# Three routed layers in one stage each: slot table by matrix products, rows gathered instead of scattered, bias as a product per tile

## The diff under test

One stage per routed layer.

Norm, routing and loop of a routed layer become one stage, and the weight loads are issued by SyncE inside it, four experts ahead, with one signal for each expert. No sorted copy of the rows is made. The normalised rows and their weights are stored once in token order; a table that holds the token number of every slot is made by products of one-hot matrices (which lane, which tile, which token) on TensorE; and GpSimd gathers each tile's rows from DRAM by that table, three tiles ahead in a ring of four. Empty slots point to a row of zeros. Ranks and bases are one accumulated group of products instead of 16 additions on VectorE. The second bias is no longer added to the residual in the routing stage: it is split into three bfloat16 parts, and one product per tile adds it to the tile's result. The hidden banks, result banks and transposition banks are doubled, and ScalarE takes a tile's function and its weighting one after the other. In the first layer GpSimd adds the joined sum to the residual, behind the split of the bias.

```diff
-ROW = D + EXPERTS + 1
+ROW = D + EXPERTS
-SEND_AHEAD = 3
+RING = 4
...
-class Routing:
...
-class Gate:
...
-def route(core, name, kind, gate, routing, stream):
...
-def load_experts(core, ctx, name, w1, b1, w2):
...
-def routed_feed_forward(core, name, experts, routing, func, stream, affineT=None, last=False):
...
+def routed_layer(core, name, kind, src, stream, func, gate_w, gate_b, w1, b1, w2, b2=None, affine=None, last=False):
...
+    table = dram["scratch_rows"][0:TOK + 1, :]
+    joined = src is not x
+    local = kind == "threshold"
+    G = {"top2": 2, "threshold": EXPERTS, "top1": 1}[kind]
+    S = min(G * NT + EXPERTS, EXPERTS * NT)
+    W = NT if local else S
+    COLS = G * W if local else W
...
+        R_BANK, H_BANK, Y_BANK, RANK_BANK, TABLE_BANK = (0, 7), (1, 3), (5, 6), 5, 6
...
+            for e in range(EXPERTS + 4):
+                if e >= 4:
+                    sp.wait_ge(expert_in[e % 4], e // 4 * 32)
+                    sp.sem_inc(experts_ready, 1)
+                if e < EXPERTS:
+                    sp.dma_start(w1_sb[:, e, :, :], w1[e].rearrange("(k p) f -> p k f", p=P)).then_inc(expert_in[e % 4], 16)
+                    sp.dma_start(w2_sb[:, e, :, :], w2[e].rearrange("(f p) d -> p f d", p=P)).then_inc(expert_in[e % 4], 16)
             sp.wait_ge(acc_in, 1)
             if not last:
-                sp.dma_start(core.x[:], stream.rearrange("(t p) d -> p t d", p=P)).then_inc(x_in, 16)
+                sp.dma_start(x[:], stream.rearrange("(t p) d -> p t d", p=P)).then_inc(x_in, 16)
...
-            def add_rows(s, u, i):
+            pool.memset(pad_row[:], 0.0).then_inc(pad_ready, 1)
+            pool.memset(ones_b[:], 1.0).then_inc(made, 1)
+            pool.memset(chosen[:, NT, :], 0.0).then_inc(made, 1)
+            pool.memset(pad_id[:], float(TOK)).then_inc(made, 1)
+            pool.wait_ge(made, 3)
+            pool.tensor_copy(ids[:, COLS:COLS + 3], pad_id[:].broadcast_to([P, 3])).then_inc(made, 1)
+            pool.wait_ge(params_in, PARAMS)
+            pool.tensor_copy(before_b[:], before).then_inc(made, 1)
...
+            pool.dma_start(opened[:], dram["lane"]).then_inc(y_out, 16)
...
+                pool.memset(b2_pick[:], 0.0).then_inc(b2_split, 1)
...
+                pool.tensor_copy(b2_parts[:], b2_rest).then_inc(b2_split, 1)
+                pool.wait_ge(b2_split, 5)
+                pool.tensor_tensor(b2_rest, b2_rest, b2_parts[:], ALU.subtract).then_inc(b2_split, 1)
...
+                pool.tensor_copy(b2_parts[0:1], b2_rest[0:1]).then_inc(b2_split, 1)
+            if joined:
+                pool.tensor_tensor(x[:], x[:], src[:], ALU.add).then_inc(added, 1)
+            def gather(s, v):
+                if local:
+                    at = pool.value_load(column[0:1, bass.ds(s, 1)], min_val=0, max_val=COLS + 1)
+                else:
+                    at = s
+                pool.tensor_copy(row_ids[:, v:v + 1], ids[:, bass.ds(at, 1)]).then_inc(ids_in, 1)
+                pool.wait_ge(ids_in, s + 1)
+                pool.sem_inc(ids_seen, 1)
+                pool.indirect_dma_start(rows[:, v, :], None, table, bass.IndirectOffsetOnAxis(ap=row_ids[:, v:v + 1], axis=0),
+                                        bounds_check=TOK, oob_is_err=False).then_inc(rows_in[v], 16)
+            def add_rows(s, u, v, i, last_pair):
+                pool.wait_ge(y_out, s * 16 + 16)
+                pool.sem_inc(y_free, 1)
+                with pool.If(i + u < last_pair):
+                    gather(s + 3, (v + 3) % RING)
                 pool.wait_ge(y_sb, s + 3)
                 pool.sem_inc(y_taken, 1)
-                pool.indirect_dma_start(stream, bass.IndirectOffsetOnAxis(ap=ids[:, u:u + 1], axis=0), y[:, u, :], None,
+                pool.indirect_dma_start(stream, bass.IndirectOffsetOnAxis(ap=row_ids[:, v:v + 1], axis=0), y[:, v, :], None,
                                         bounds_check=TOK - 1, oob_is_err=False, compute_op=ALU.add).then_inc(y_out, 16)
...
+            pool.wait_ge(ids_done, 1)
+            pool.wait_ge(stored, 16 * 3)
+            last_pair = pool.value_load(last_pair_sb[:], min_val=0, max_val=S // 2 - 1)
+            for s in range(3):
+                with (pool.If(last_pair > 0) if s == 2 else nullcontext()):
+                    at = pool.value_load(column[0:1, s:s + 1], min_val=0, max_val=COLS + 1) if local else s
+                    pool.tensor_copy(row_ids[:, s:s + 1], ids[:, bass.ds(at, 1)]).then_inc(ids_in, 1)
+                    pool.wait_ge(ids_in, s + 1)
+                    pool.indirect_dma_start(rows[:, s, :], None, table, bass.IndirectOffsetOnAxis(ap=row_ids[:, s:s + 1], axis=0),
+                                            bounds_check=TOK, oob_is_err=False).then_inc(rows_in[s], 16)
+            pool.wait_ge(x_stored, 16)
+            pool.sem_inc(y_free, RING - 1)
+            last_pair = each_tile(pool, add_rows)
+            pool.wait_ge(y_out, last_pair * 32 + 48)
             pool.sem_inc(acc_in, 1)
...
+            pe.wait_ge(made, 8)
+            pe.wait_ge(chosen_done, 1)
+            counts = ps[:, RANK_BANK, 0:(NT + 1) * EXPERTS]
+            pe.matmul(counts, before_b[:], chosen[:].rearrange("p t e -> p (t e)"), start=True, stop=False)
+            for t in range(NT):
+                mm = pe.matmul(counts[:, (t + 1) * EXPERTS:], ones_b[:], chosen[:, t, :].unsqueeze(1).broadcast_to([P, NT - t, EXPERTS]),
+                               start=False, stop=(t == NT - 1))
+            mm.then_inc(rank_mm, 1)
+            pe.wait_ge(parts_done, 1)
+            for g in range(G):
+                pe.wait_ge(lanes_done, g + 1)
+                for t in range(NT):
+                    at = ps[:, TABLE_BANK, g * 2 * W:(g + 1) * 2 * W] if local else ps[:, TABLE_BANK, 0:2 * W]
+                    mm = pe.matmul(at, lane_hits[:, g % 2, t, :], id_parts[:, g, t].rearrange("p i w -> p (i w)"),
+                                   start=(t == 0 and (local or g == 0)), stop=(t == NT - 1 and (local or g == G - 1)))
+                mm.then_inc(table_mm, 1)
+            def transpose_rows(s, u, v):
+                pe.wait_ge(rows_in[v], (s - v) * 4 + 16)
                 pe.wait_ge(rT_sb, s + 1)
                 for k in range(KD):
-                    mm = pe.transpose(ps[:, R_BANK, k * P:(k + 1) * P], rows[:, u, k * P:(k + 1) * P], core.ident[:])
+                    mm = pe.transpose(ps[:, R_BANK[u], k * P:(k + 1) * P], rows[:, v, k * P:(k + 1) * P], core.ident[:])
...
             def first(s, u):
                 pe.wait_ge(rT_sb, s + 2)
                 pe.wait_ge(w1_in, s + 1)
-                pe.wait_ge(hT_sb, s * 2 + 3)
+                pe.wait_ge(hT_sb, s * 2 + 1)
                 for f in range(FB):
                     for k in range(KD):
-                        mm = pe.matmul(ps[:, H_BANK + f // 4, f % 4 * P:(f % 4 + 1) * P], w1_tile[:, u, k, f * P:(f + 1) * P],
+                        mm = pe.matmul(ps[:, H_BANK[u] + f // 4, f % 4 * P:(f % 4 + 1) * P], w1_tile[:, u, k, f * P:(f + 1) * P],
                                        rowsT[:, u, k, :], start=(k == 0), stop=(k == KD - 1))
                     if f % 4 == 3:
                         mm.then_inc(h_mm, 1)
...
+            def second(s, u, e):
                 pe.wait_ge(hT_sb, s * 2 + 5)
-                pe.wait_ge(y_sb, s + 2)
+                pe.wait_ge(y_sb, s + 1)
                 for f in range(FB):
-                    mm = pe.matmul(ps[:, Y_BANK, 0:D], hT[:, u, f, :], w2_sb[:, bass.ds(e, 1), f, :], start=(f == 0), stop=(f == FB - 1))
+                    mm = pe.matmul(ps[:, Y_BANK[u], 0:D], hT[:, u, f, :], w2_sb[:, bass.ds(e, 1), f, :], start=(f == 0),
+                                   stop=(f == FB - 1 and b2 is None))
+                if b2 is not None:
+                    mm = pe.matmul(ps[:, Y_BANK[u], 0:D], b2_pick[:], b2_parts[:].rearrange("p (e d) -> p e d", e=EXPERTS)[:, bass.ds(e, 1), :],
+                                   start=False, stop=True)
                 mm.then_inc(y_mm, 1)
...
+            if joined:
+                dve.wait_ge(added, 1)
+            for t in range(NT):
+                dve.tensor_scalar(xn[:, t, :], src[:, t, :], moments[:, t, 0:1], rstd[:, t:t + 1], ALU.subtract, ALU.mult).then_inc(tile_normed, 1)
+            dve.wait_ge(params_in, PARAMS)
...
+                first_best(lg, m1, t1)
+                link(dve.scalar_tensor_tensor(lg[:], t1, -3e38, lg[:], ALU.mult, ALU.add))
+                first_best(lg, m2, t2)
+                dve.tensor_tensor(picked, t1, t2, ALU.add).then_inc(chosen_done, 1)
+                dve.tensor_tensor(m2[:], m2[:], m1[:], ALU.subtract).then_inc(act_in, 1)
...
+            dve.wait_ge(rank_mm, 1)
...
+            else:
+                link(dve.scalar_tensor_tensor(slot[:], per_expert(start), float(P), ranks, ALU.mult, ALU.add))
+                for k in range(G):
+                    link(dve.tensor_tensor(picks[:, k], picks[:, k], slot[:], ALU.mult))
```

(122 more changed lines are left out.)

484 lines of the change are left out of this document (189 added, 295 removed).

## The computation

```python
# first: two experts per token
topv, topi = jax.lax.top_k(logits, TOPK)
gw = jax.nn.softmax(topv, axis=-1)
ew = jnp.sum(jax.nn.one_hot(topi, E, dtype=h.dtype) * gw[..., None], axis=1)
hid = jax.nn.relu(jnp.einsum('td,edf->etf', h, W1) + b1[:, None, :])
out_e = jnp.einsum('etf,efd->etd', hid, W2) + b2[:, None, :]
moe = jnp.einsum('etd,te->td', out_e, ew)
# second: every expert over the threshold
probs = jax.nn.sigmoid(x_flat @ Wg + bg)
weights = probs * (probs > THRESHOLD)
# third: one expert
max_prob = jnp.max(route, axis=1, keepdims=True)
max_ind = jnp.argmax(route, axis=1)
```

## The kernel as it stood

| | before |
|---|---|
| time, median of 3 runs | 2717.78 us (2717.55 to 2722.61) |
| the profiled execution's own time, and its span | 2697.85 us, 2695.9 us |
| TensorE (PE) busy | 2071.8 us, 77% |
| VectorE (DVE), ScalarE (ACT), GpSimd (POOL) busy | 1170.9, 900.2, 447.6 us |
| first vector instruction of routed layer 1, 2, 3 | 1072.29, 1567.90, 2428.22 us |
| start of the first row tile's addition in layer 1, 2, 3 | 1241.06, 1702.86, 2552.50 us |
| start of the last one | 1515.90, 2216.93, 2689.20 us |
| tiles in the loops of layer 1, 2, 3 | 38, 68, 20 |
| row scatters, row additions on GpSimd | 176 of 1079 ns, 106 of 1632 ns and 20 to the output |

### One profiled run, no edit

The page is one execution under the profiler, slowest core; times in us unless marked ns, Lnnn a source line. Parts: engine busy times, 40 slices in busy tenths (PEclk is TensorE's granted clock), DMA queues, the critical chain, the costliest instruction groups (busy, mean ns, idle before and its releaser), DMA issues. The chain is left out here.

```text
span 2695.9 us, 39760 instructions
## 1 busy us (share of the span) xinstructions
PE 2071.8 (77%) x11896; PEld 1540.7 (57%) x11897; DVE 1170.9 (43%) x2758; ACT 900.2 (33%) x1852; POOL 447.6 (17%) x363
## 2 busy tenths in 40 slices
PE   6689979255999997228999634999999971993398
PEld 5476847122232223217899532898898861683397
DVE  6856730835777773232333333222222214673122
ACT  2403421124777774002333210333333320440021
POOL 0100000001000000061222103445435520000422
PEclk9799989677999999558999865999999995995699
DMA  4002110022111110731212271222222211008111
GB/s 133 0 16 94 57 34 0 18 82 80 46 46 37 40 31 9 249 107 29 34 33 34 48 246 65 59 45 53 56 45 49 46 27 55 1 1 282 57 32 27
DMA packets 135158, 161.93 MB, mean 60 GB/s; under 512 B 25994, under 2 KB 114835, under 8 KB 135029
## 3 DMA queue, kind: packets, MB, share of 16 engines
q1 hardware_dynamic: 106709, 127.47, 14.8%
q0 software_dynamic: 28032, 32.60, 6.7%
q10 hardware_dynamic: 288, 0.39, 0.1%
HBM read 113.47 MB, written 58.82 MB: 64 GB/s over the span
## 5 line engine op out<-in xcount | busy, mean ns | idle before, releaser
L1454 PE MATMUL banks<-m_rowsT,x_normT 128*128 128x128 f32 x4032 | 486.6, 280 | 28.6 <-DVE m_rowsT L1516 14.7
L1454 PEld LDWEIGHTS banks<-m_rowsT,x_normT 128*128 128x128 f32 x4032 | 472.3, 195 | 58.7 <-issue 49.4
L1464 PE MATMUL banks<-e_w,m_hT 128*128 x2016 | 456.3, 379 | 2.5 <-ACT m_y L1549 2.5
L1464 PEld LDWEIGHTS banks<-e_w,m_hT 128*128 128x128 f32 x2016 | 373.2, 190 | 49.2 <-issue 3.7
L1539 ACT ACTIVATE m_hT<-banks,m_bias 128x128 f32<-128x128 f32 x848 | 241.7, 368 | 383.4 <-PE banks L1454 383.4
L1962 ACT ACTIVATE sh_pT<-banks 128x1024 f32<-128x1024 f32 x256 | 250.8, 1024 | 27.1 <-PE banks L1921 27.1
L1411 POOL DMA_INDIRECT scratch_acc<-m_y,m_ids x106 | 173.0, 1632 | 514.8 <-ACT m_y L1549 465.0
L1520 DVE COPY m_ids<-m_rows 128x1 int32<-128x1 int32 x126 | 19.3, 153 | 503.2 <-POOLq L1417 503.2
L1501 DVE TENSOR_SCALAR x_normT<-e_w 128x2048 f32 x129 | 159.4, 1236 | 147.6 <-PEq L1470 92.1
L1006 POOL DMA_INDIRECT scratch_rows<-x_norm,r_place x176 | 189.9, 1079 | 131.3 <-issue 53.0
L1986 DVE TENSOR_REDUCE sh_mhalf<-banks 128x1 f32<-128x512 f32 x308 | 194.2, 682 | 36.5 <-PE banks L1870 36.5
(11 more groups left out here) (324 smaller groups left out, 2647.3 us busy)
## 6 DMA issues: line engine op xcount, KB each, us to landing
e_w<-L_W SPq DMA_DIRECT2D x32, 1024.0 KB, 12.3
m_rows<-scratch_rows SPq DMA_DIRECT2D x126, 132.5 KB, 2.1
e_w<-L1f_W SPq DMA_DIRECT2D x16, 1024.0 KB, 12.0
a_bt<-bias SPq DMA_DIRECT2D x16, 616.0 KB, 3.8
scratch_parts<-sp_part SPq DMA_DIRECT2D x48, 128.0 KB, 1.9
sh_ks<-scratch_parts SPq DMA_DIRECT2D x96, 64.0 KB, 2.2
sh_qs<-scratch_parts SPq DMA_DIRECT2D x90, 64.0 KB, 2.3
scratch_acc<-x_resid SPq DMA_DIRECT2D x2, 2048.0 KB, 9.2
```

The costliest lines, as they stand in the source:

```text
L1454: mm = pe.matmul(ps[:, H_BANK + f // 4, f % 4 * P:(f % 4 + 1) * P], w1_tile[:, u, k, f * P:(f + 1) * P], rowsT[:, u, k, :], start=(k == 0) ...
L1464: mm = pe.matmul(ps[:, Y_BANK, 0:D], hT[:, u, f, :], w2_sb[:, bass.ds(e, 1), f, :], start=(f == 0), stop=(f == FB - 1))
```

## On the chip

New time over old: 0.9251, so faster.

The time fell from 2717.66 us (2709.96 to 2722.61, 4 runs) to 2514.3 us (2507.44 to 2518.4, 4 runs): ratio 0.9251, 95% interval 0.9221 to 0.9282, or 203 us less. The traced execution after has a span of 2505.7 us. The kernel before was traced once more in the experiments, with a span of 2712.9 us where the first trace has 2695.9. The first traced execution took 2697.85 us, less than every timed run of that kernel, and the second 2714.84 us, near the median. The table shows both, by start times in the traces (us); an entry runs from a layer's first vector instruction to its first expert product.

The account below looks back on a forecast made before the run. TensorE was taken to bound the tile loops and to be mostly idle in the three entries. 2718 less 170 us for the entries and 20 for the loops gave 2528, stated as 2530 us, range 2475 to 2600.

Parts of the forecast that it names:

- Entries of 380 us would become 210: Three routed layers' entries, first vector instruction to first expert product: 380 us together become 210, 170 us less.
- 70 us for each layer: Estimate for each entry after the change: about 45 us norm, gate and ranks, plus 25 us new chain.
- the 41.45 us hold: First layer's entry: norm waits 41.45 us while SyncE issues all weight loads; the change was to remove it.
- 25 us forecast in each entry: In each entry: table, ids, stores and first gather put at 25 us.
- 36 us back from gathering three tiles ahead: Loops: pace about 7.5 us a tile against 7.24 undisturbed; up to 0.3 us on 126 tiles, near 36 us.
- 14 us for the bias product: Loops: bias product costs about half of 1.04/4 us, 0.13 us on 106 tiles, 14 us.
- 20 us less net: Loops: the gain of near 36 us less the bias product's 14 us, about 20 us less.
- The risk named: Loops: GpSimd's per-tile chain takes 8.9 instead of 7.5 us, loops lose 176 us, time about 2725 us; slower 0.05.

## Looking back

### Why the time fell by 203 us, and which steps of the prediction held

**The main cause.** The three routed layers reach their first expert product earlier. Their entries, from a layer's first vector instruction to its first expert product, took 152.1, 119.2 and 108.8 us and take 93.7, 77.0 and 51.4 us, 158 us less in sum; the spans of the traces differ by 190 us with the first trace of before and by 207 with the second. Two parts of the 158 us are tested:
- GpSimd's pass of scatters (53.7, 33.9 and 33.1 us, 121 us) is gone, and the gather after it is three transfers. That this pass set the end of each entry was shown in the kernel before: ten scatters more in each layer lengthened the entries by 15.8, 15.2 and 15.8 us. What the whole pass was worth is read from its length; no run put it back.
- The hold is gone: in the kernel before, a stage could not end until SyncE had issued all of the layer's loads, so that the norm (first layer) or the gate (second and third) had to wait. Put back into the changed kernel it lengthened the entries of the second and third layers by 26.5 and 25.3 us and the time by 44 us by the ratios (0.9412 instead of 0.9251) or 50 by the medians.

Against these, the new table and the wait for the stored rows lengthened the stretch from the gate to GpSimd's first scatter or gather by 32 us in sum, 26 of them in the second layer.

**Entries of 380 us would become 210: held nearly, 222.** The sum was forecast as 70 us for each layer, and no layer has that. The step that failed is the first layer's: the 41.45 us hold was taken to be saved there. It was replaced. With the hold gone, the norm waited 43.05 us for GpSimd's joined sum, and with the hold put back the entry grew only by some 4 us. Where the hold did pay, 26.5 and 25.3 us in the second and third layers, the forecast had named none. The three entries miss the 70 us by +24, +7 and -19 us, and that their sum still came near is in part luck. Moving the sum ahead of the split of the bias shortened the entry to 79.3 and 82.6 us in two orders, and not to 70: VectorE's normalising then met GpSimd's split and took 17.8 and 17.9 us instead of 5.26. The sum itself also began only 10.5 and 12.1 us after the last thing that the traces show it could have waited for on GpSimd; why stays open. The Trainium skill, "SBUF — State Buffer", section "Who interferes with whom", says that VectorE in its two-port modes and GpSimd take a shared port pair as an exclusive lock, so that the loser blocks for the whole instruction. The trace agrees as to the waiting, and does not show the mode: five normalising operations in a row lasted 2.00, 4.215, 2.03, 4.205 and 2.02 us, where the median is 0.41 us, beside five GpSimd operations of 1.89, 4.05, 1.88, 4.04 and 1.88 us.

**25 us forecast in each entry for the new chain of table, stores and first gather.** Too little in the second layer: its eight lane compares alone take VectorE 17.70 us, and from the gate's start to GpSimd's first copy 51.2 us pass instead of 25.6. Too much in the third, with one compare, whose entry is 51.4 us and ends with the stored rows: its table is ready at 2331.5 and GpSimd goes on at 2336.28.

**The loops, forecast to get 36 us back from gathering three tiles ahead and to pay 14 us for the bias product, 20 us less net.** The bias product was sized right: 0.11 us a tile by the pace (7.35 us with it, 7.24 without), where 0.13 was forecast (106 tiles, 12 us instead of 14). TensorE is now busy 252.48 of 255.00 us of the first loop. What was sized wrong is the gain: 0.3 us was taken for each of 126 tiles, but by its additions the third loop ran at 7.19 us a tile already before (20 tiles, 2552.50 to 2689.20) and had nothing to give. From the first product to the last addition the first layer needs 289.6 us instead of 291.5, and the third, which has no bias product, needs 161.4 instead of 158.8 to the end. In the second it is 523.0 us instead of 529.9 in one trace of before and 547.2 in another, so 7 to 24 us less, and this stretch is also what separates the two traces of before. Over the three loops that makes 6 us less with the first of them and 25 with the second, where 20 was forecast.

**The risk named, that GpSimd's chain of gather and addition takes over 7.5 us a tile and slows the loops: not so.** The chain keeps TensorE's pace of 7.35 us; in 485 us of the second loop TensorE waited 1.2 us for gathered rows. It may have little room left: in 24 of 35 tiles of the first loop the rows to add were ready before GpSimd came to them.

**What the prediction did not see.** Behind the second loop 33.9 us passed before between the last addition and the reload of the residual; after it is 4.7 us, 29 us less. In both traces of before 15 packets of instruction loading fall into this stretch, and none after. The scatters in the loop's body, which the change took out, are not enough to explain it: with the same body and 20 more scatters ahead of it in the program the stretch is 10.2 us without such a packet, and the loop itself has 2 packets instead of 22. That points to where the code lies; it is not shown by itself, and how it comes about stays open. The Trainium skill, "Runtime: NRT & Kernel Launch", section "Instruction fetch mechanics", says that a taken branch whose target is not in the fetched window waits for a load of code by DMA. The packets fit that; no run here shows which branch takes them.

The total came out at 2514 us where 2530 was forecast, inside the range, and part of that closeness is luck: 12 us too much credit for the entries, and 29 us not foreseen behind the second loop, pull in opposite ways. The loops add between 14 us too much credit and 5 too little, by the trace of before that is taken, and ahead of the first routed layer 5 us more passed than before.

### What to carry to other kernels

When a wait is taken away, look for the next thing that ends at nearly the same time on another engine before booking its length: here a 41 us hold gave way to a 43 us wait. Check too whether the new work on GpSimd can run beside VectorE at all. And read an experiment's effect at the stretch that it touches: 47 us put into three entries showed as 15 us in the time, in the main because 24 us fell away behind a loop that the edit had not touched.

### What the runs showed of the hardware

- VectorE's 16 normalising operations took 17.8 us beside GpSimd's elementwise work and 5.26 us without it; five of them stretched from 0.41 to between 2.00 and 4.215 us, each about as long as the GpSimd operation beside it (1.88 to 4.05 us).
- The stretch behind one unchanged GpSimd loop took 33.9, 33.8 or 10.2 us, with 15, 15 or no packets of instruction loading, the last with 20 scatters more ahead of it in the program. The loop itself had 22, 22 and 2 packets.
- An indirect scatter of 128 rows costs GpSimd 1.28 us from one to the next (0.97 us and a gap of 0.30).
